# SyncE's transfers in the attention edge stage: node rows stored in the middle of the next group, loads paced by the copies of v

## The chip, the cores and the metric

One Trainium2 chip, one of its cores. The metric is the device time of one execution in microseconds (us), of the kernel before the median of 3 runs. The engines are TensorE (PE, with its weight loads as PEld), VectorE (DVE), ScalarE (ACT), GpSimd (POOL) and SyncE (SP), which here only issues DMAs.

## The reference

Two graph layers over 50,000 nodes of 128 features and 50,000 edges sorted by destination. The change touches the attention stage of the first:

```python
h = jnp.maximum(_layernorm(x, axis=-1), 0.0)
# transformer_conv on layer_norm(h): 4 heads of 32
q, k, v = (h @ Wq.T + bq), (h @ Wk.T + bk), (h @ Wv.T + bv)
e = edge_attr @ We.T
k_j = k[src] + e;  v_j = v[src] + e
alpha = jnp.einsum('ehc,ehc->eh', q[dst], k_j) / np.sqrt(C)
a = jnp.exp(alpha - segment_max(alpha, dst)[dst])
out = segment_sum(a / segment_sum(a, dst)[dst] * v_j, dst)
skip = h @ Wskip.T + bskip        # for each node
```

A gate from `out` and `skip`, a feed-forward layer and a second, simpler convolution follow; they stay as they are.

## The kernel before

The kernel is a row of stages. An earlier stage has written the normalized node rows to `z_table` in HBM. The attention edge stage (its phase opens at L654) takes 49 groups of 1024 edges, each as G = 8 tiles of 128, in four parts u = 0 to 3 of two tiles. Beside the edges of group g it also works on the 1024 nodes of group g: their skip projection, their normalized rows h, and x with a bias added go side by side into `node_sb` and from there into `node_table` (1540 KB a group), which a later stage reads.

Every engine runs the same pipeline of depth 2 (`pipeline`, L60 on): one call of its `half(new, old)` does the new group and finishes the old one. Buffers that cross engines have two slots, taken in turn by groups. What each engine does in a half:

- POOL (`gather_ends`, L238 to L246): for each part four indirect DMAs, two of z rows by source into `zs` and two by destination into `zd`, 16 a group. The gather of a part waits until PE has transposed the part eight before it.
- PE (L809 to L992): `turn_ea`; for each part `turn` (transposes of zs and zd, L841), `turn_nodes`, `project` (q, k and v, L844 to L860), `count`, and `skips` (L822, matmul L827), which waits for the copy of v of the same part, as both use the bank p_v; `add_up` sums the old group's messages.
- ACT (L994 to L1093), strictly in this order at the start of a half: `copy_z` 0, the exponentials of the old group, `copy_nodes` 0, `copy_z` 1, `keep_h` 0 (L1017), `copy_v` 0 (L1003). `keep_h` writes h into `node_sb`; its first part waits for the load of `xe` and for `skip_out[slot]`, the semaphore of the DMA that stored this slot of `node_sb` two groups earlier (L1021). `copy_v` of part u increments `v_copied`. `copy_sums` writes the summed rows of the old group into `rows_sb`.
- DVE (L1096 to L1181): `scan` of the old group, `compare` (which needs `dst_sb`, L1112), then for each part `score`, `message`, `count` and `add_b2` (also into `node_sb`, with the same wait for `skip_out`, L1131).
- SP (L741 to L798): its pipeline has depth 3, `half(ahead, new, old)`. While the compute engines are in the half of group `new`, it issues in this order: zn and xe of the group ahead, the destination ids and the two penalty rows of `new`, and, after it has waited for the last sums of `old`, the rows of `old` (L777) and then the node rows of `old` (L787). The node rows of `old` were complete at the end of the half before. SP's waits block all that stands behind them in its program.

After the last group the carried sums are joined across tiles (`join`), which needs the rows stored last.

Of the kernel before, what the change touches and what calls it, by code (L numbers as in the profile page):

```python
# [33 lines left out]
P = 128  # L34
D = 128
H = 4
# [3 lines left out]
G = 8  # L40
GR = G * P
# [14 lines left out]
def at_least(eng, sem, value):  # L56

    if isinstance(value, int) and value <= 0:
        return
    eng.wait_ge(sem, value)  # L60


def hold(eng, sem):


    eng.sem_inc(sem, 1)  # L66
# [56 lines left out]
def build(nc, x, src, dst, ea, ln1g, ln1b, wq, bq, wk, bk, wv, bv, we, wskip, bskip, wbeta,  # L123
          ln2g, ln2b, w1, b1, w2, b2, wl, bl, out):
    N, E = x.shape[0], src.shape[0]
    NGN = -(-N // GR)
    NGE = -(-E // GR)
    TE, EP = NGE * G, NGE * GR
    HI = N // P + 1
    RB = max(r for r in range(1, P + 1) if TE % r == 0)  # L130
    NB = TE // RB
# [4 lines left out]
    def first_row(g):  # L136
        return N - GR if isinstance(g, int) and g == NGN - 1 else g * GR
# [7 lines left out]
    dst16 = dram("dst16", [EP], U16)  # L145
    pen_f = dram("pen_f", [EP])
    pen_b = dram("pen_b", [EP])
    through_d = dram("through_d", [TE])
    z_table = dram("z_table", [N + 1, D])
    rows0 = dram("rows0", [EP + 1, ROW0])  # L150
    rows1 = dram("rows1", [EP + 1, ROW1])
    node_table = dram("node_table", [N, NODE])
# [5 lines left out]
    with ExitStack() as top:  # L158
# [28 lines left out]
        held = sem("held")  # L187
# [60 lines left out]
        with phase() as (ctx, t, s):  # L248
# [207 lines left out]
            with block:  # L456
                @block.sync
                def _(sp):
                    nodes_a_sync(sp)

                    sp.wait_ge(rows_set, 3)
                    for table, rows in ((dst16, d16), (pen_f, pf), (pen_b, pb)):
                        sp.dma_start(table.rearrange("(b r e) -> r b e", b=NB, r=RB), rows[:]).then_inc(rows_out, 16)
                    sp.wait_ge(thr_set, 1)
                    for b in range(NB):
                        sp.dma_start(through_d[b * RB:(b + 1) * RB].unsqueeze(1), thr[:, b:b + 1]).then_inc(thr_out, 16)
                    sp.wait_ge(thr_out, 16 * NB)
                    sp.dma_start(through[:], through_d.unsqueeze(0).broadcast_to([P, TE])).then_inc(thr_in, 16)
                    sp.wait_ge(thr_in, 16)
                    sp.wait_ge(rows_out, 48)  # L470
# [183 lines left out]
        with phase(early, sum(gathered, [])) as (ctx, t, s):  # L654
# [8 lines left out]
            penf_sb, penb_sb = t("penf_sb", [G * H, 2, P]), t("penb_sb", [G * H, 2, P])  # L663
            dst_sb = t("dst_sb", [P, 2, GR], U16)
# [5 lines left out]
            rows_sb = t("rows_sb", [P, 2, G, ROW0])  # L670
# [4 lines left out]
            zn, zn_t = t("zn", [P, 2, G, D]), t("zn_t", [P, 2, 2, P])  # L675
            node_sb = t("node_sb", [P, 2, G, NODE])
            xe, norm_e = t("xe", [P, 2, G, D]), t("norm_e", [P, 2, 2, G])
            xe_in = [s(f"e0_xe_in{a}") for a in range(2)]
            norm_set, h_kept, xb_kept = s("norm_set"), s("h_kept"), s("xb_kept")
            p_alpha, p_back, p_ea = p_small[0:G * H, 0:P], p_small[:, P:P + 2 * G * H], p_small[:, 256:256 + P]  # L680

            dst_in, pen_in, stored = ([s(f"{n}{a}") for a in range(2)] for n in ("e0_dst_in", "e0_pen_in", "e0_stored"))
            turned, z_copied, projected, valued, q_ready, scored, v_copied = (s(n) for n in ("turned", "z_copied", "projected", "valued", "q_ready", "scored", "v_copied"))
            meta_ready, ea_turned, ea_ready, alpha_ready, alpha_turned = (s(n) for n in ("meta_ready", "ea_turned", "ea_ready", "alpha_ready", "alpha_turned"))
            scanned, weighted, back_turned, weights_ready = (s(n) for n in ("scanned", "weighted", "back_turned", "weights_ready"))
# [40 lines left out]
            with block:  # L726
# [12 lines left out]

                @block.sync  # L740
                def _(sp):  # L741
                    def half(ahead, new, old):
                        if ahead:
                            g, slot, use = ahead
                            at_least(sp, node_turned, 4 * (g - 1))
                            hold(sp, held)
                            rows = z_table[bass.ds(first_row(g), GR), :].rearrange("(p t) d -> p t d", t=G)
                            sp.dma_start(zn[:, slot], rows).then_inc(zn_in[slot], 16)
                            at_least(sp, h_kept, 4 * (g - 1))
                            at_least(sp, xb_kept, 4 * (g - 1))  # L750
                            hold(sp, held)
                            rows = x[bass.ds(first_row(g), GR), :].rearrange("(p t) d -> p t d", t=G)
                            sp.dma_start(xe[:, slot], rows).then_inc(xe_in[slot], 16)
                        if new:
                            g, slot, use = new
                            at_least(sp, same_ready, 4 * (g - 1))
                            hold(sp, held)
                            sp.dma_start(dst_sb[:, slot], dst16[bass.ds(g * GR, GR)].unsqueeze(0).broadcast_to([P, GR])).then_inc(dst_in[slot], 16)
                            at_least(sp, scanned, 3 * (g - 1))
                            hold(sp, held)  # L760
                            for to, of in ((penf_sb, pen_f), (penb_sb, pen_b)):
                                rows = of[bass.ds(g * GR, GR)].rearrange("(t e) -> t e", t=G).unsqueeze(1).broadcast_to([G, H, P])
                                sp.dma_start(to[:, slot], rows).then_inc(pen_in[slot], 16)
                        if old:
                            g, slot, use = old
                            late = isinstance(g, int) and g >= NGE - 2
                            if isinstance(g, int) and g == NGE - 2:
                                load_ends(sp)
                            sp.wait_ge(sums_copied, 4 * g + 4)
                            hold(sp, held)  # L770
                            if late:
                                sp.wait_ge(weights_ready, 2 * g + 2)
                                top = RB - G * (NGE - g)
                                for home, at in ((last_r, P - 1), (first_r, 0)):
                                    sp.dma_start(home[top:top + G, NB - 1, :], rows_sb[at:at + 1, slot]).then_inc(new_ends_in, 16)
                            rows = rows0[bass.ds(g * GR, GR), :].rearrange("(t p) c -> p t c", p=P)
                            sp.dma_start(rows, rows_sb[:, slot]).then_inc(stored[slot], 16)  # L777
                            if isinstance(g, int) and g == NGN - 1:

                                sp.wait_ge(skip_out[1 - slot], 16 * ((g - 1) // 2 + 1))  # L780
                            sp.wait_ge(skip_kept, 4 * g + 4)
                            sp.wait_ge(h_kept, 4 * g + 4)
                            hold(sp, held)
                            sp.wait_ge(xb_kept, 4 * g + 4)
                            hold(sp, held)
                            rows = node_table[bass.ds(first_row(g), GR), :].rearrange("(p t) d -> p t d", t=G)
                            sp.dma_start(rows, node_sb[:, slot]).then_inc(skip_out[slot], 16)  # L787
                    def load_ends(sp):
                        for n in range(2):
                            sp.wait_ge(stored[n], 16 * ((NGE - 1 - n) // 2))  # L790
                        whole, rest = (NB - 1) * RB * P, (TE - 2 * G) * P
                        for home, at in ((last_r, P - 1), (first_r, 0)):
                            ends = rows0[0:whole, :].rearrange("(b r e) c -> r b e c", b=NB - 1, r=RB)[:, :, at, :]
                            sp.dma_start(home[:, 0:NB - 1, :], ends).then_inc(old_ends_in, 16)
                            ends = rows0[whole:rest, :].rearrange("(r e) c -> r e c", e=P)[:, at, :]
                            sp.dma_start(home[0:RB - 2 * G, NB - 1, :], ends).then_inc(old_ends_in, 16)

                    pipeline(sp, NGE, 3, half)  # L798
                    sp.wait_ge(rows_set, HB)
                    for b in range(HB):  # L800
                        n = min(P, HI - b * P)
                        sp.dma_start(node_row_d[b * P * P:(b * P + n) * P].rearrange("(h l) -> h l", l=P), row_i[0:n, b, :]).then_inc(at_rows_out, 16)
                    sp.wait_ge(at_rows_out, 16 * HB)
                    load_table(sp, node_row_d, node_row, at_rows_in)
                    for n in range(2):
                        sp.wait_ge(stored[n], 16 * ((NGE - n + 1) // 2))
                        sp.wait_ge(skip_out[n], 16 * ((NGE - n + 1) // 2))
# [463 lines left out]
        with phase(bridge, [fixed, at_rows_in, at_rows_out]) as (ctx, t, s):  # L1271
            ps = lambda name: ctx.enter_context(nc.psum_tensor(name, [P, 512], F32))
            WAYS = 4
            node_sb = t("node_b", [P, WAYS, G, NODE])
# [611 lines left out]
```

## Time and profile before

| | us |
|---|---|
| median of 3 runs (3539.97 to 3544.64) | 3540.98 |
| the profiled execution | 3542.35 |
| its span, first to last instruction | 3540.6 |

| engine | busy us | share of the span |
|---|---|---|
| PE | 2264.9 | 64% |
| DVE | 2215.8 | 63% |
| ACT | 1735.6 | 49% |
| POOL | 2330.3 | 66% |

The mean granted TensorE clock is 0.813 of full speed. The page also cuts the span into 40 equal slices of 88.5 us and gives each a digit for the busy tenths. The attention edge stage is roughly slices 4 to 19:

```
PE   0004777777777777775699999998334333555554
DVE  8995555555555555555799999997111111778777
ACT  7993444444444444443587787777111111443433
POOL 6776655555555555551777777774777775777776
PEclk9998888888888888887899999999565555555656
DMA  6554545544554454454666667773566675466776
```

Such shares are means over a stage. What a change in it is worth can't be read from them, only from which wait ends last at each step. In the timeline rows further down the columns are: start, duration, engine, line, operation, output<-input, the count of merged instructions, and in brackets the idle time of that engine just before and what ended it.

### The profile page before, as it was taken

The page shows a single profiled execution, that of the slowest core. Times are in us where ns is not written, and L with a number is a line of the kernel's source. Part 1 is how long each engine was busy: PE and PEld are TensorE (multiplying, and loading weights), DVE is VectorE, ACT ScalarE, POOL GpSimd, SP SyncE. Part 2 cuts the span into 40 slices and gives each one's busy share as a digit, 9 for nine tenths or more (in the row PEclk, how much of TensorE's full clock was granted, in tenths as well). Part 3 has the DMA queues.
Part 4 walks back from the last instruction along what each step waited for, and adds up shares of the span by engine and source line. Part 5 has one row for each costly group of instructions (what it writes and reads, how often), then busy time and mean ns, then how long its engine had stood idle before and what let it go on. Part 6 is the DMA issues. An engine that isn't in the chain of part 4 may idle for free. (4 is left out here: it accounts for less than half of the span.)

```text
span 3540.6 us, 56223 instructions
## 1 busy us (share of the span) xinstructions
PE 2264.9 (64%) x13632; PEld 1924.5 (54%) x13632; DVE 2215.8 (63%) x8819; ACT 1735.6 (49%) x4322; POOL 2330.3 (66%) x2380
## 2 busy tenths in 40 slices
PE   0004777777777777775699999998334333555554
PEld 0003776777677767774477777776333332444444
DVE  8995555555555555555799999997111111778777
ACT  7993444444444444443587787777111111443433
POOL 6776655555555555551777777774777775777776
PEclk9998888888888888887899999999565555555656
DMA  6554545544554454454666667773566675466776
GB/s 208 193 188 122 166 157 180 175 158 158 186 170 158 162 193 159 158 172 140 194 212 212 199 209 216 203 206 105 120 132 130 132 134 113 131 157 146 147 153 124
DMA packets 275115, 582.04 MB, mean 164 GB/s; under 512 B 58940, under 2 KB 167881, under 8 KB 262425
## 3 DMA queue, kind: packets, MB, share of 16 engines
q1 hardware_dynamic: 211214, 446.21, 38.9%
q0 software_dynamic: 63424, 133.57, 18.7%
q10 hardware_dynamic: 378, 1.26, 0.1%
q14 instruction: 75, 0.61, 0.1%
q8 instruction: 24, 0.39, 0.0%
HBM read 344.67 MB, written 237.56 MB: 164 GB/s over the span
## 5 line engine op out<-in xcount | busy, mean ns | idle before, releaser
L244 POOL DMA_INDIRECT zs<-z_table,src_col x392 | 373.8, 954 | 430.9 <-PE p_tr L841 332.9
L1775 POOL DMA_INDIRECT aggc<-rows,node_row x392 | 397.0, 1013 | 128.6 <-issue 128.3
L1359 POOL DMA_INDIRECT agg<-rows,at_n x392 | 399.1, 1018 | 114.5 <-issue 113.6
L1614 POOL DMA_INDIRECT h2s<-h_table,src_col x392 | 372.2, 950 | 129.4 <-issue 112.9
L244 POOL DMA_INDIRECT zd<-z_table,dst_col x392 | 373.1, 952 | 125.4 <-issue 124.8
L1695 PE MATMUL p_sum<-h2s,same 128*128 128x129 f32 x784 | 203.5, 435 | 309.2 <-DMA h2s<-h_table,src_col 250.8
L1412 PEld LDWEIGHTS p_f<-w_t,act 128*128 128x128 f32 x3136 | 357.9, 192 | 23.4 <-issue 23.4
L1403 PE MATMUL p_f<-z_t,w_t 128*128 128x512 f32 x784 | 349.8, 599 | 15.6 <-ACT z_t L1439 15.6
L1412 PE MATMUL p_f<-w_t,act 128*128 128x128 f32 x3136 | 358.1, 275 | 0.0
L1695 PEld LDWEIGHTS p_sum<-h2s,same 128*128 128x128 f32 x784 | 172.5, 320 | 340.1 <-issue 296.8
L1671 DVE TENSOR_SCALAR same<-dst_sb,dst_g 128x128 f32<-128x128 uint16 x392 | 83.4, 303 | 400.3 <-DMA dst_sb<-dst 347.7
L827 PE MATMUL p_v<-wsk_t,zn_t 128*128 128x129 f32 x784 | 151.4, 324 | 255.7 <-issue 255.7
L1023 ACT ACTIVATE node_sb<-xe,norm_e 128x128 f32<-128x128 f32 x392 | 170.7, 486 | 267.2 <-DMA node_table<-node_sb 267.2
L1726 ACT ACTIVATE rows_sb<-p_sum 128x258 f32<-128x258 f32 x196 | 75.6, 386 | 428.6 <-PE p_sum L1695 415.9
L1443 ACT ACTIVATE act<-p_f,b_col 128x512 f32<-128x512 f32 x392 | 267.5, 683 | 23.3 <-PE p_f L1403 9.9
L1793 ACT ACTIVATE h2c<-x1c,normc 128x128 f32<-128x128 f32 x392 | 155.9, 480 | 245.2 <-DVE dinv_g L1833 219.0
L827 PEld LDWEIGHTS p_v<-wsk_t,zn_t 128*128 128x128 f32 x784 | 121.9, 222 | 260.8 <-issue 260.8
L1403 PEld LDWEIGHTS p_f<-z_t,w_t 128*128 128x128 f32 x784 | 145.4, 190 | 191.1 <-issue 162.8
L1104 DVE TENSOR_TENSOR q_sb<-p_qk,bq_row 128x256 f32<-128x256 f32 x196 | 83.3, 425 | 264.7 <-PE p_qk L852 264.7
L1813 PE MATMUL p_mt<-ident,mixed 128*128 128x128 f32 x392 | 90.3, 407 | 210.9 <-DVE mixed L1839 210.9
L1819 PE MATMUL p_w<-wl_t,m_t 128*128 128x128 f32 x784 | 181.8, 426 | 58.9 <-DVE total L1848 58.9
L1819 PEld LDWEIGHTS p_w<-wl_t,m_t 128*128 128x128 f32 x784 | 169.8, 329 | 76.1 <-ACT m_t L1800 71.8
(312 smaller groups left out, 6508.5 us busy)
## 6 DMA issues: line engine op xcount, KB each, us to landing
node_table<-node_sb SPq DMA_DIRECT2D x49, 1540.0 KB, 7.9
node_b<-node_table SPq DMA_DIRECT2D x49, 1540.0 KB, 6.8
rows<-rows_sb SPq DMA_DIRECT2D x49, 576.0 KB
h_table<-h2b SPq DMA_DIRECT2D x49, 516.0 KB, 2.7
rows<-rows_sb SPq DMA_DIRECT2D x49, 516.0 KB, 5.9
xa<-in_x_dram SPq DMA_DIRECT2D x49, 512.0 KB, 3.8
z_table<-za SPq DMA_DIRECT2D x49, 512.0 KB, 2.9
zn<-z_table SPq DMA_DIRECT2D x49, 512.0 KB, 8.4
```

The lines of the kernel that those rows point to most:

```text
L244: pool.indirect_dma_start(out=to[:, slot, k], out_offset=None, in_=z_table, in_offset=bass.IndirectOffsetOnAxis(ap=col[:, g * G + k:g * G ...
L827: last = t_.matmul(p_skip[:, k * (D + 1):(k + 1) * (D + 1)], zn_t[:, n % 2, k], wsk_t[:], start=True, stop=True)
L1023: last = a.activation(node_sb[:, slot, k, D + 1:2 * D + 1], xe[:, slot, k], ACT.Relu, bias=norm_e[:, slot, 1, k:k + 1], scale=norm_e[:, sl ...
L1359: pool.indirect_dma_start(out=agg[:, ring, k], out_offset=None, in_=rows0, in_offset=bass.IndirectOffsetOnAxis(ap=at_n[:, ring, k:k + 1], ...
L1403: t_.matmul(p_f1[c][:, :], w1_t[:, c * P:(c + 1) * P], z2_t[:, q].rearrange("p a b -> p (a b)"), start=True, stop=True).then_inc(S["f1_don ...
L1412: last = t_.matmul(p_f2[q][:, k * D:(k + 1) * D], act1[:, q, c, k * P:(k + 1) * P], w2_t[:, c], start=(c == 0), stop=(c == 3))
L1443: a.activation(act1[:, q, c], p_f1[c][:, :], ACT.Relu, bias=b1_col[:, c:c + 1]).then_inc(S["f1_copied"], 1)
L1614: pool.indirect_dma_start(out=h2s[:, slot, k], out_offset=None, in_=h2_table, in_offset=bass.IndirectOffsetOnAxis(ap=src_col[:, g * G + k: ...
L1695: last = nc.tensor.matmul(p_sum[u][:, j * ROW1:(j + 1) * ROW1], same[:, slot, 2 * u + j], h2s[:, slot, 2 * u + j], start=True, stop=True)
L1775: pool.indirect_dma_start(out=agg[:, slot, k], out_offset=None, in_=rows1, in_offset=bass.IndirectOffsetOnAxis(ap=node_row[:, g, k:k + 1], ...
L1793: last = a.activation(h2[:, slot % 2, k], x1_sb[:, slot, k], ACT.Relu, bias=norm[:, slot, 1, k:k + 1], scale=norm[:, slot, 0, k:k + 1])
L1819: last = t_.matmul(p_w[q][:, k * D:(k + 1) * D], m_t[:, q, k], wl_t[:], start=True, stop=True)
```

## The change

Only the SP program of the attention edge stage changes; the other engines' instructions are the same. The body of `half` is split into functions with the same waits and the same DMAs, and called in a new order, with three new waits on `v_copied`:

1. zn of the group ahead, then the penalty rows of the new group;
2. after the first copy of v of the new group: the node rows of the old group;
3. after the second: xe of the group ahead;
4. after the third: the destination ids of the new group;
5. after the last sums of the old group: the rows of the old group.

For the last group the node rows now go out ahead of its summed rows. The core of the diff:

```diff
                     def half(ahead, new, old):
                         if ahead:
-                            (zn of the group ahead, then its xe)
+                            load_nodes(*ahead)
+                        if new:
+                            load_pens(*new)
+                            if old:
+                                sp.wait_ge(v_copied, 4 * new[0] + 1)
+                                hold(sp, held)
+                        if old:
+                            store_nodes(*old)
+                        if new and old and ahead:
+                            sp.wait_ge(v_copied, 4 * new[0] + 2)
+                            hold(sp, held)
+                        if ahead:
+                            load_x(*ahead)
                         if new:
-                            (destination ids, then the penalty rows)
+                            if old:
+                                sp.wait_ge(v_copied, 4 * new[0] + 3)
+                                hold(sp, held)
+                            load_ids(*new)
                         if old:
-                            (wait for the sums, rows of old, then node rows of old)
+                            store_rows(*old)
```

and of the new functions the two that hold the stores:

```diff
+                    def store_nodes(g, slot, use):
+                        if isinstance(g, int) and g == NGN - 1:
+                            sp.wait_ge(skip_out[1 - slot], 16 * ((g - 1) // 2 + 1))
+                        sp.wait_ge(skip_kept, 4 * g + 4)
+                        sp.wait_ge(h_kept, 4 * g + 4)
+                        hold(sp, held)
+                        sp.wait_ge(xb_kept, 4 * g + 4)
+                        hold(sp, held)
+                        rows = node_table[bass.ds(first_row(g), GR), :].rearrange("(p t) d -> p t d", t=G)
+                        sp.dma_start(rows, node_sb[:, slot]).then_inc(skip_out[slot], 16)
+
+                    def store_rows(g, slot, use):
+                        late = isinstance(g, int) and g >= NGE - 2
+                        if isinstance(g, int) and g == NGE - 2:
+                            load_ends(sp)
+                        sp.wait_ge(sums_copied, 4 * g + 4)
+                        hold(sp, held)
...
+                        rows = rows0[bass.ds(g * GR, GR), :].rearrange("(t p) c -> p t c", p=P)
+                        sp.dma_start(rows, rows_sb[:, slot]).then_inc(stored[slot], 16)
```

## Rows read from the trace of the kernel before

**Rows 1.** Busy us by engine, granted clock, DMA share: the attention edge stage.
```profile
core 0: us, PE busy (x) PEld busy (x) DVE busy (x) ACT busy (x) POOL busy (x), PEclk, DMA share, GB/s
...
308.90:1650.60 1341.70, 1023.64 (x7265) 950.83 (x7265) 719.03 (x2666) 586.13 (x1570) 735.24 (x772) 0.87 0.50 165
```

**Rows 2.** Waits in 300 to 1650 us: total us, times, longest.
```profile
POOL zs L244 <- PE p_tr L841: 332.9, 125, 4.5
ACT node_sb L1023 <- DMA node_table<-node_sb: 267.2, 47, 7.2
...
PE p_v L827 <- issue: 255.7, 51, 6.7
```

**Rows 3.** Timeline of ACT, 1021 to 1029 us.
```profile
1026.75 0.88 ACT L1023 ACTIVATE node_sb<-xe,norm_e 128x128 f32<-128x128 f32 x2 [5.41 <-DMA node_table<-node_sb]
1027.54 0.37 ACT L1006 ACTIVATE v_sb<-p_v 128x264 f32<-128x264 f32 x1
```

**Rows 4.** Timeline of all engines, 1000 to 1030 us.
```profile
1007.48 0.39 ACT L1006 ACTIVATE v_sb<-p_v 128x264 f32<-128x264 f32 x1 [2.67 <-PE p_v L859]
...
1011.66 0.39 ACT L1006 ACTIVATE v_sb<-p_v 128x264 f32<-128x264 f32 x1 [0.96 <-PE p_v L859]
...
1017.72 0.30 PE L834 MATMUL p_small<-ident,metag 128*128 128x128 f32 x1
...
1018.85 0.34 SPq L787 DMA_DIRECT2D node_table<-node_sb  x1
...
1019.42 0.94 POOL L244 DMA_INDIRECT zs<-z_table,src_col  x1 [4.53 <-PE p_tr L841]
```

**Rows 5.** DMA issues of the whole span: KB each, median us to landing.
```profile
node_table<-node_sb SPq DMA_DIRECT2D x49, 1540.0 KB, 7.9
...
xe<-in_x_dram SPq DMA_DIRECT2D x49, 512.0 KB, 9.4
...
agg<-rows,at_n POOLq DMA_INDIRECT x392, 4.0
```

**Rows 6.** PE's `turn_ea` (L834): ns min/median/max, first and last start.
```profile
L834 PE MATMUL p_small<-ident,metag x49: 272/300/448, 325.6 to 1613.0; 128*128 128x128 f32 x49
```

**Rows 7.** Shorter stretches of the stage; columns as in rows 1.
```profile
346.10:365.00 18.90, 18.05 (x148) 16.65 (x149) 14.78 (x55) 11.60 (x31) 14.33 (x16) 1.00 0.31 95
1000.90:1008.00 7.10, 7.07 (x37) 7.02 (x37) 3.94 (x16) 2.65 (x8) 4.12 (x6) 0.58 0.48 162
1008.00:1012.20 4.20, 4.20 (x39) 4.12 (x37) 2.82 (x11) 2.80 (x7) 2.73 (x3) 1.00 0.17 47
992.00:1004.00 12.00, 6.57 (x43) 6.12 (x43) 4.88 (x17) 3.99 (x13) 7.65 (x8) 0.83 0.99 337
```

**Rows 8.** Timeline of PE, 300 to 372 us: starts of halves 1 and 2.
```profile
346.10 0.30 PE L834 MATMUL p_small<-ident,metag 128*128 128x128 f32 x1 [0.87 <-DVE lohig L1162]
...
365.01 0.30 PE L834 MATMUL p_small<-ident,metag 128*128 128x128 f32 x1
```

**Rows 9.** Timeline of DVE, 1019 to 1021.5 us: the first compare.
```profile
1020.29 0.48 DVE L1117 TENSOR_SCALAR same<-dst_sb,metag 128x128 f32<-128x128 uint16 x2
```

**Rows 10.** Landing of the 49 loads of ids (L758).
```profile
DMA to landing us min/median/max: 3.9/9.3/10.5
```

**Rows 11.** Timeline of POOL, 300 to 420 us: gathers 1, 31 and 45 in the stage.
```profile
308.92 0.94 POOL L244 DMA_INDIRECT zs<-z_table,src_col  x1 [4.53 <-issue]
...
346.56 0.94 POOL L244 DMA_INDIRECT zs<-z_table,src_col  x1 [0.30 <-issue]
...
364.57 0.95 POOL L244 DMA_INDIRECT zs<-z_table,src_col  x1 [0.30 <-issue]
```

**Rows 12.** Gathers of L244 in the stage: ns min/median/max.
```profile
L244 POOL DMA_INDIRECT zs<-z_table,src_col x388: 938/944/1125, 299.6 to 1582.6; - x194
```

**Rows 13.** Timeline of PE: the last part of group 48 is transposed.
```profile
1630.18 0.38 PE L841 MATMUL p_tr<-ident,zs 128*128 128x128 f32 x2
```

**Rows 14.** Timeline of SP: the last store of summed rows.
```profile
1650.60 0.45 SPq L777 DMA_DIRECT2D rows<-rows_sb  x1
```

More of the change, by code:

```diff
@@ L741, in _, with load_nodes, load_x @@
                 def _(sp):
+                    def load_nodes(g, slot, use):
+                        at_least(sp, node_turned, 4 * (g - 1))
+                        hold(sp, held)
+                        rows = z_table[bass.ds(first_row(g), GR), :].rearrange("(p t) d -> p t d", t=G)
+                        sp.dma_start(zn[:, slot], rows).then_inc(zn_in[slot], 16)
+                    def load_x(g, slot, use):
+                        at_least(sp, h_kept, 4 * (g - 1))
+                        at_least(sp, xb_kept, 4 * (g - 1))
+                        hold(sp, held)
+                        rows = x[bass.ds(first_row(g), GR), :].rearrange("(p t) d -> p t d", t=G)
+                        sp.dma_start(xe[:, slot], rows).then_inc(xe_in[slot], 16)
@@ new lines, in load_ids, with load_pens @@
+                    def load_ids(g, slot, use):
+                        at_least(sp, same_ready, 4 * (g - 1))
+                        hold(sp, held)
+                        sp.dma_start(dst_sb[:, slot], dst16[bass.ds(g * GR, GR)].unsqueeze(0).broadcast_to([P, GR])).then_inc(dst_in[slot], 16)
+                    def load_pens(g, slot, use):
+                        at_least(sp, scanned, 3 * (g - 1))
+                        hold(sp, held)
+                        for to, of in ((penf_sb, pen_f), (penb_sb, pen_b)):
+                            rows = of[bass.ds(g * GR, GR)].rearrange("(t e) -> t e", t=G).unsqueeze(1).broadcast_to([G, H, P])
+                            sp.dma_start(to[:, slot], rows).then_inc(pen_in[slot], 16)
@@ new lines, in store_rows @@
+                    def store_rows(g, slot, use):
[3 more added lines that the diff above has]
+                        sp.wait_ge(sums_copied, 4 * g + 4)
+                        hold(sp, held)
+                        if late:
+                            sp.wait_ge(weights_ready, 2 * g + 2)
+                            top = RB - G * (NGE - g)
+                            for home, at in ((last_r, P - 1), (first_r, 0)):
+                                sp.dma_start(home[top:top + G, NB - 1, :], rows_sb[at:at + 1, slot]).then_inc(new_ends_in, 16)
+                        rows = rows0[bass.ds(g * GR, GR), :].rearrange("(t p) c -> p t c", p=P)
+                        sp.dma_start(rows, rows_sb[:, slot]).then_inc(stored[slot], 16)
@@ L742, in half @@
                     def half(ahead, new, old):
                         if ahead:
-                            g, slot, use = ahead
-                            at_least(sp, node_turned, 4 * (g - 1))
-                            hold(sp, held)
-                            rows = z_table[bass.ds(first_row(g), GR), :].rearrange("(p t) d -> p t d", t=G)
-                            sp.dma_start(zn[:, slot], rows).then_inc(zn_in[slot], 16)
-                            at_least(sp, h_kept, 4 * (g - 1))
@@ L750, in half @@
[L750 to L753, printed above, removed]
-                        if new:
[L755 to L763, printed above, removed]
@@ L764, in half @@
-                        if old:
[L765 to L787, printed above, removed]
@@ new lines, in half @@
+                            load_nodes(*ahead)
[3 more added lines that the diff above has]
+                                sp.wait_ge(v_copied, 4 * new[0] + 1)
+                                hold(sp, held)
+                        if old:
+                            store_nodes(*old)
+                        if new and old and ahead:
+                            sp.wait_ge(v_copied, 4 * new[0] + 2)
+                            hold(sp, held)
@@ L788, in load_ends @@
+                        if ahead:
+                            load_x(*ahead)
+                        if new:
+                            if old:
+                                sp.wait_ge(v_copied, 4 * new[0] + 3)
+                                hold(sp, held)
+                            load_ids(*new)
+                        if old:
+                            store_rows(*old)
                     def load_ends(sp):
```

## The prediction

> **What bounds the kernel now.** I read in this order: the span by stretches, to find the stage; who waited for whom in it; one group's order of time; then the DMA issues. The stage that the change touches runs from 308.9 to 1650.6 us, 1341.7 of 3540.6 us [rows 1]. In it no engine is full: PE is busy 1023.6, GpSimd (POOL) 735.2. The waits say why [rows 2]: ScalarE (ACT) stood 267.2 us, 47 times, before `keep_h` (L1023) for the DMA that stores node_sb; PE stood 255.7 us before `skips` (L827); POOL 332.9 us for PE's transposes (L841). These are one chain and must not be added. In one group ACT sits idle 5.41 us until 1026.75, waiting for the store [rows 3]; `copy_v` (L1006) is behind `keep_h` on ACT, and PE's `skips` needs it, so PE stands for as long; POOL, at most eight parts ahead of PE, stops in turn (4.53 us before its gather at 1019.42) [rows 4]. The store itself is issued at 1018.85 [rows 4], at the end of SyncE's (SP's) step, though its data was complete a whole half earlier, and lands 7.9 us later in the median [rows 5]. A half is one call of `half` on the compute engines; 48 of them span 325.6 to 1613.0 us at PE's `turn_ea`, so 26.82 us each [rows 6].
>
> **What the stall costs.** It costs twice. Besides the 5.4 us, PE's granted clock falls behind it: the part from 1000.9 to 1008.0 took 7.1 us at a granted 0.58 (mostly the 1.2 GHz level), the next one, of the same work, 4.2 us at 1.00 (2.4 GHz) [rows 7]. So 5.4 + 2.9 = 8.3 us. The trace also holds one half with full work and no stall, since the first slots were free: 346.10 to 365.01, 18.9 us, clock 1.00 [rows 7, 8]. 18.9 + 8.3 = 27.2 against 26.82 measured: the account closes.
>
> **The change, part by part.**
> - The node store moves from the end of SP's step to just after the first v copy of the next group. In the half that starts at 1017.72 [rows 4], ACT reached `keep_h` at 1026.75 - 5.41 = 1021.34, 3.6 us in, and the copy ended at 1027.91 [rows 3], which is 4.8 us in without the 5.41. With halves of 20.5 us (below) the next need of the slot is 20.5 + 3.6 - 4.8 = 19 us after the issue, for a store of 7.9 us. The stall goes. I count no remainder.
> - The load of xe moves behind the second v copy (1007.87, the end of the instruction at 1007.48). The next need of xe is the next `keep_h`, at 1021.34: 13.5 us for a landing of 9.4 [rows 3 to 5]. Cost nothing; if that cover were gone it would be the same wait on ACT again.
> - The load of destination ids moves behind the third copy (which ended at 1012.05) and is needed by `compare` at 1020.29 [rows 4, 9]: 8.2 us against 9.3 in the median [rows 10]. This is the tightest. Its 9.3 was measured behind the store, zn and xe, in a stretch where the DMA engines are 0.99 busy; between 1008.0 and 1012.2 they are at 0.17 [rows 7]. Now only xe (512 KB) was queued 4.2 us ahead. Bounds: 0 to 9.3 - 8.2 = 1.1 us per half; nothing can be gained here. I take 0, as even 1.1 is less than the room that the next limit leaves (20.5 - 18.9 = 1.6).
> - The penalty loads stay behind zn, only earlier by two DMAs; the rows store stays at the end with the same wait. Zn is still issued first. Cost nothing.
> - Three waits on v_copied per step are new on SP. Behind them are queued xe, the ids, the rows store and the next zn; the rows store waits for the last sums anyway, which come after the last v copy, so nothing is delayed to beyond where the list above has it. SP has no compute.
> - At the end of the stage the last node store comes before the last rows store instead of 0.7 us behind: nothing, what follows hangs on the rows.
>
> **What is late next.** PE alone would give halves of 18.9 us. POOL can't: it issues 16 gathers a group. While it ran freely beside a fully working VectorE (DVE), 14 intervals from 346.56 to 364.57 took 18.01 us, 1.286 each [rows 11]; the shortest gather, 0.938, with its gap of 0.30 gives 1.24, the median 0.944 gives 1.247 [rows 12]. DVE was busy 14.78 of 18.9 us there (0.78) [rows 7]; in a half of 20.5 us the same work is 0.72, so I take 1.247 + 0.039 x 0.72/0.78 = 1.283, and 16 x 1.283 = 20.5 us a group. PE would wait 1.6 us a half, for the gather of the fourth part.
> The Trainium skill ("SBUF — State Buffer", the box on DVE blocking DMA) says that a VectorE instruction in a two-port mode locks GpSimd out, which then can't write its DMA descriptors; this speaks against a change that makes POOL the pacer beside a busier DVE. The rows show such a cost only at up to 1.125 - 0.938 = 0.19 us on a gather; its full price is a rival below.
>
> **The sum.** First gather in the stage at 308.92 [rows 11], 772 in it [rows 1]: the last starts at 308.92 + 771 x 1.283 = 1298.1. It lands 4.0 us later (the indirect gathers into agg, the nearest with a landing) [rows 5]: 1302.1. In the kernel before, the transpose that takes the last part began at 1630.18 and the last rows store was issued at 1650.60 [rows 13, 14], 20.4 us with no stall within. New end 1322.5, saved 328.1. The profiled execution took 3542.35 us (span 3540.6), 1.4 above the median 3540.98; 3540.98 - 328.1 = 3212.9, said 3213. What follows the stage is shifted, not changed. Ends: at 1.247 a gather 3185; PE as the only limit would be 47 x 7.9 = 371 us, which POOL forbids.
>
> **Rivals.**
> 1. PE's clock stays a cost. The wait for a gather is once a half, 1.6 us, longer if store and gathers collide. If PE falls to 1.2 GHz for a part in each half, the half is 18.9 + 2.9 = 21.8: half 48 starts at 325.6 + 20.5 + 47 x 21.8 = 1370.7 in place of 1613.0, 3299. For: the drop behind each idle stretch of 5 us. Against: the free half, with 0.87 us idle just ahead of it [rows 8], was granted 1.00, and a PE that lags gets its gathers early, so the wait goes away by itself.
> 2. A load takes the store's place (ids or xe late). At the ids' longest landing [rows 10] they come 10.5 - 8.2 = 2.3 us late, and a half becomes 18.9 + 2.3 = 21.2: half 48 starts at 346.1 + 47 x 21.2 = 1342.5, 3271. For: only 8.2 us of room. Against: the DMA engines idle at that time.
> 3. DVE locks POOL out. As a mechanism of this kernel: every gather at the longest seen, 1.125 + 0.30 = 1.425, ends the stage 218.6 us early: 3322. Against: 0.944 is the median beside all kinds of DVE work. By the Trainium skill ("SBUF — State Buffer", the same box) a gather that meets such a VectorE instruction waits for its end.
> 4. The change doesn't do what it says: the store still ends last before `keep_h`, because zn's load and the gathers hold it up. It would need a landing above 19 us against 7.9; then 3541, no difference.
> 5. Slower: PE waits in short pieces for each gather and its clock never comes back to 2.4 GHz. Place: every part of every half; price 2.9 us a part, a half of 18.9 + 4 x 2.9 = 30.5 us, 47 x 3.7 = 173 us more: 3714. It decides from (26.82 - 18.9) / 2.9 = 2.7 slow parts of four. Against it: PE would be busy 18 of 20.5 us, and is granted 1.00 in the half where it is busy 18.05 of 18.9 [rows 7].
>
> **How the numbers follow.** POOL paces, 3180 to 3240: 0.62. Rival 1: 0.13. Rival 2: 0.10. Rival 3: 0.04. No difference: 0.04. Slower: 0.04. A gain smaller than all these: 0.03. The range reaches from 1.247 a gather to just past rivals 1 and 2, 3180 to 3305, and holds 0.85. Beyond 0.2% (7 us), about what a measurement can tell here: faster 0.92, within 0.04, slower 0.04.
>
> **What would show it.** ACT's wait at L1023 for the node store gone; SP's issue at the node store's line right behind the first v copy; PE's `turn_ea` 20.5 us apart in the late groups; POOL's wait for L841 near nothing, all its gaps 0.30; PE's new idle time at L841, released by a gather; clock above 0.95 in the stage. Wrong would be: the ids' DMA as releaser of DVE at L1117, xe's as that of ACT, or a clock below 0.9 with halves over 21.5 us.

## The result, and the profile after

The changed kernel takes 3198.26 us (median of 8 runs, 3195.86 to 3200.11), the kernel before in as many runs 3540.99: a ratio of 0.9025, with a 95% interval of 0.9016 to 0.9035. That is 343 us less; forecast were 328 less, 3213 us in a range of 3180 to 3305. The profiled execution has a span of 3195.8 us, 344.8 less than before.

The page of the changed kernel, three of the lines with 40 equal slices of its span (79.9 us each); the edge stage is now roughly slices 4 to 16:

```profile
PE   0001899999999999389999999963444443555554
...
PEclk9998999999999999699999999985555555656555
DMA  6555577776766676556666777726666663567776
```

In the edge stage PE goes from sevens mostly to nines and its clock digit from 8 to 9. The stage by itself (busy us by engine, granted clock, DMA share, GB/s), from the same start to its new last rows store:

```profile
308.90:1308.00 999.10, 903.24 (x7265) 823.91 (x7265) 725.16 (x2666) 588.30 (x1570) 738.19 (x771) 0.99 0.68 223
```

Against [rows 1] the instruction counts of PE, DVE and ACT are the same and the stage is 343 us shorter. PE's busy time fell from 1023.6 to 903.2 us for the same 7265 matmuls, as the granted clock rose from 0.87 to 0.99. That is 120 us; the rest of the gain is idle time that PE no longer has.

The waits of PE and POOL in the stage (total us, times, longest):

```profile
PE p_sum L905 <- ACT rows_sb L1056: 27.8, 48, 0.6
PE p_tr L868 <- DMA zd<-z_table,dst_col: 27.2, 23, 2.5
```

```profile
POOL zd L244 <- issue: 117.6, 386, 0.3
POOL zs L244 <- issue: 115.0, 365, 4.1
POOL zs L244 <- PE p_tr L868: 6.7, 22, 0.3
```

The waits of [rows 2] are gone: ACT no longer waits for the node store at all, PE no longer before `skips`, and POOL's 332.9 us for PE are 6.7 in 22 pieces of at most 0.3 us, the gap that POOL leaves between any two gathers. PE has a new wait, for the gather by destination before the transposes, 23 times. Its first one is this:

```profile
701.35 0.44 PE L868 MATMUL p_tr<-ident,zs 128*128 128x128 f32 x2 [1.48 <-DMA zd<-z_table,dst_col]
```

POOL starts well ahead of PE, and up to there PE runs at its own pace: the 18 halves from 345.83 to 689.73 us take 19.1 us each, while POOL needs 20.2 for its 16 gathers (below), so PE catches up. From 701 us on the lead of POOL is used up, and PE waits for a gather in nearly three of four halves. One half in the timeline of all engines:

```profile
791.03 0.30 PE L861 MATMUL p_small<-ident,metag 128*128 128x128 f32 x1
...
792.06 0.34 SPq L746 DMA_DIRECT2D zn<-z_table  x1
...
794.50 0.86 ACT L1050 ACTIVATE node_sb<-xe,norm_e 128x128 f32<-128x128 f32 x2
...
795.71 0.39 ACT L1033 ACTIVATE v_sb<-p_v 128x264 f32<-128x264 f32 x1 [0.34 <-PE p_v L886]
...
796.57 0.36 SPq L776 DMA_DIRECT2D node_table<-node_sb  x1
...
800.53 0.34 SPq L753 DMA_DIRECT2D xe<-in_x_dram  x1
...
802.61 0.44 PE L868 MATMUL p_tr<-ident,zs 128*128 128x128 f32 x2 [1.32 <-DMA zd<-z_table,dst_col]
...
806.31 0.33 SPq L758 DMA_DIRECT2D dst_sb<-dst  x1
```

`keep_h` follows its predecessor without a gap, 3.5 us into the half; `copy_v` 0 ends at 796.10 and SP issues the node store 0.5 us later. PE's only long gap of the stretch is 1.32 us, before the transposes of the fourth part.

The gathers of the stage (busy us, mean ns, then idle before), their first and last in it, and PE's `turn_ea` (L861), first and last start:

```profile
L244 POOL DMA_INDIRECT zs<-z_table,src_col x386 | 370.2, 959 | 121.4 <-issue 114.7 <-PE p_tr L868 6.7
L244 POOL DMA_INDIRECT zd<-z_table,dst_col x386 | 368.9, 956 | 117.6 <-issue 117.0 <-PE p_tr L868 0.6
```

```profile
307.69 0.94 POOL L244 DMA_INDIRECT zs<-z_table,src_col  x1 [4.08 <-issue]
```

```profile
1280.76 1.03 POOL L244 DMA_INDIRECT zd<-z_table,dst_col  x1 [0.30 <-issue]
```

```profile
L861 PE MATMUL p_small<-ident,metag x49: 272/300/447, 325.4 to 1275.2; 128*128 128x128 f32 x49
```

```profile
1287.71 0.44 PE L868 MATMUL p_tr<-ident,zs 128*128 128x128 f32 x2 [2.50 <-DMA zd<-z_table,dst_col]
```

```profile
1308.42 0.44 SPq L790 DMA_DIRECT2D rows<-rows_sb  x1
```

So the gathers are (1280.76 - 307.69) / 771 = 1.262 us apart, without a break, and 16 of them are 20.2 us. The 48 halves take 19.79 us in the mean; the 24 from 791.03 to 1275.2 take 20.2, POOL's pace. POOL's row of gathers has no break in it from the start, and so it sets the end of the stage, although PE waits for it only in the second part.

### The profile page after: what moved, and what is told of

Same layout as the page of the kernel before. It is cut to its first block and busy times, and to the rows that moved or that the text cites. A ratio compares the mean times of both kernels' runs of the same rounds, so it can differ in the third digit from the quotient of the medians.

```text
span 3195.8 us, 56476 instructions
## 1 busy us (share of the span) xinstructions
PE 2145.7 (67%) x13632; PEld 1797.0 (56%) x13632; DVE 2223.2 (70%) x8819; ACT 1738.4 (54%) x4322; POOL 2332.4 (73%) x2380
## 5 line engine op out<-in xcount | busy, mean ns | idle before, releaser
L244 POOL DMA_INDIRECT zs<-z_table,src_col x392 | 376.2, 960 | 130.7 <-issue 116.2
L244 POOL DMA_INDIRECT zd<-z_table,dst_col x392 | 374.7, 956 | 119.5 <-issue 118.9
L1840 PEld LDWEIGHTS p_mt<-ident,mixed 128*128 128x128 f32 x392 | 71.2, 209 | 222.0 <-DVE mixed L1866 181.3
L1460 ACT ACTIVATE z<-x_l,norm 128x128 f32<-128x128 f32 x343 | 137.4, 481 | 90.6 <-DVE norm L1575 90.6
```

The source lines that it names most:

```text
L244: pool.indirect_dma_start(out=to[:, slot, k], out_offset=None, in_=z_table, in_offset=bass.IndirectOffsetOnAxis(ap=col[:, g * G + k:g * G ...
L1460: last = a.activation(z2[:, k], x_l[:, slot, k], ACT.Identity, bias=norm2[:, slot, 1, k:k + 1], scale=norm2[:, slot, 0, k:k + 1])
L1840: last = t_.transpose(p_mt[q][:, k * P:(k + 1) * P], mixed[:, 4 * q + k], ident[:])
```

## The experiments

Each is compared with the kernel before on its own chip by the ratio; the changed kernel's is 0.9025. Nine of them belong to two questions: which part of the change works, and whether POOL is the limit. The others try the prices of the clock and of DVE.

**The node store alone.** All loads in one burst as before, only the store moved (here and below the diffs leave out the `hold` line behind each wait):

```diff
 if ahead:
     load_nodes(*ahead)
+    load_x(*ahead)
 if new:
+    load_ids(*new)
     load_pens(*new)
     if old:
         sp.wait_ge(v_copied, 4 * new[0] + 1)
 if old:
     store_nodes(*old)
-if new and old and ahead:
-    sp.wait_ge(v_copied, 4 * new[0] + 2)
-if ahead:
-    load_x(*ahead)
-if new:
-    if old:
-        sp.wait_ge(v_copied, 4 * new[0] + 3)
-    load_ids(*new)
-if old:
     store_rows(*old)
```

> Only the node store is moved (zn, xe, ids and penalties in one burst at the start of SP's step as before, then the wait for the first copy of v, the node store, and the rows store at the end). Theory (the store's landing before keep_h was the whole stall, and POOL's gathers at 1.262 us each pace what is left): ACT's wait for the node store is 0, PE's turn_ea is about 20.2 us apart in late groups, about 3198 us, within 7 us of the changed kernel. Rival (the spreading of the loads over the half is needed, as the burst delays the gathers or the store): halves of 21 to 23 us, 3235 to 3330 us, with DMA as releaser of ACT or PE.

Measured: 3207.42 us, ratio 0.9030 (0.8989 to 0.9071). PE's last `turn_ea` starts within 3 us of the changed kernel's:

```profile
L852 PE MATMUL p_small<-ident,metag x49: 273/300/446, 323.8 to 1277.9; 128*128 128x128 f32 x49
```

The store's place alone brings the whole gain, within what these runs can tell (the intervals are some 14 us to either side); the theory holds and the rival falls.

**The loads alone.** The loads paced, the node store back at the end:

```diff
-if old:
-    store_nodes(*old)
 ...
 if old:
     store_rows(*old)
+    store_nodes(*old)
```

> Only the loads are reordered and paced by the copies of v; the node store stays last in SP's step. Theory: the stall before keep_h stays, as the store is issued at the same place; with nothing in front but the rows store it lands little sooner. ACT waits some 4 to 5.5 us, 47 times; 3500 to 3541 us. Rival (the queue of loads right behind the store stretches its landing, and so pacing them is half of the gain): the wait falls below 2.5 us a half, the clock stays up, under 3400 us.

Measured: 3526.22 us, ratio 0.9940 (0.9913 to 0.9967), 19 us less than the kernel before beside it. The wait is still there (waits of the stage):

```profile
ACT node_sb L1049 <- DMA node_table<-node_sb: 260.9, 47, 6.6
```

260.9 in place of 267.2 us, so the theory holds. The kernel is 0.3 to 0.9% faster all the same. That pacing the loads is the cause is not shown: the edit with more gathers below has nothing to do with the loads, and makes the kernel before faster by about as much. Once the store is early, pacing brings nothing that these runs can tell.

The page of this kernel has one more thing to say. SP issues xe and the ids at other places here, so that only zn and the two small penalty loads follow the store. Its median landing is the same as before:

```profile
node_table<-node_sb SPq DMA_DIRECT2D x49, 1540.0 KB, 7.9
```

**No pacing.** The new order without the three waits on v_copied:

```diff
-        sp.wait_ge(v_copied, 4 * new[0] + 1)
-        sp.wait_ge(v_copied, 4 * new[0] + 2)
-        sp.wait_ge(v_copied, 4 * new[0] + 3)
```

> The changed kernel's order without the three waits on v_copied: zn, penalties, node store, xe, ids back to back, rows store at the end. Theory: the node store is issued some 3 us into the half and has over 19 us; POOL paces, 3198 us within 7. Rival (the burst in one piece starves the gathers that pace): PE waits longer at the fourth part, clock below 0.95, 3220 to 3300 us.

Measured: 3206.16 us, ratio 0.9036 (0.8995 to 0.9077); the gathers end at the same time (last start 1280.0), and the clock in the stage is 0.99. Same as the changed kernel: a burst in one piece does not starve the gathers, and the three new waits are not needed for the gain.

**The store later.** Behind the third copy of v, with xe behind the first and the ids behind the second; and behind the fourth:

```diff
-        sp.wait_ge(v_copied, 4 * new[0] + 3)
+        sp.wait_ge(v_copied, 4 * new[0] + 4)
 if old:
     store_nodes(*old)
```

> The changed kernel with the node store behind the third copy of v (xe behind the first, ids behind the second). That copy ends some 15 us into a half of 20.2, and keep_h needs the slot 3.5 us into the next: 8.7 us for a store that landed in 7.9 us before. Theory (only the landing against this room counts): no wait or one under 1 us a half, which the room of PE (1.3 us a half) absorbs: 3198 to 3215 us. Rival (the store must come first, a later place brings the stall back): a wait of 2 us or more 47 times, halves of 21.5 us or more, over 3250 us.

Measured: 3207.85 us, ratio 0.9028 (0.8984 to 0.9072; its four runs spread from 3200 to 3236 us), no wait of ACT for the store.

> As with the store behind the third copy of v, but behind the fourth, which ends 5.5 us before the next keep_h (1015.8 to 1021.34 in the kernel before). Theory (only the landing against the room counts, and the early place has slack for it): the landing of 7.9 us misses it by 0.3 + 7.9 - 5.5 = 2.7 us, ACT waits for the node store again 47 times, halves of 19.0 + 2.7 = 21.7 us, half 48 starts near 346 + 47 x 21.7 = 1366, about 3290 us; if an idle time of 2.7 us is enough to bring PE's clock down too, 2.4 us a half more, about 3400 us. Rival (out of the burst the store lands much sooner than 7.9 us): wait under 1 us a half, 3200 to 3215 us.

Measured: 3203.70 us, ratio 0.9030 (0.9001 to 0.9058). Here the wait is at its edge. Timelines of SP and of ACT:

```profile
810.36 0.36 SPq L776 DMA_DIRECT2D node_table<-node_sb  x1
```

```profile
809.57 0.39 ACT L1032 ACTIVATE v_sb<-p_v 128x264 f32<-128x264 f32 x1 [1.12 <-PE p_v L885]
815.89 0.88 ACT L1049 ACTIVATE node_sb<-xe,norm_e 128x128 f32<-128x128 f32 x2 [0.50 <-DMA node_table<-node_sb]
```

The store is issued at 810.36 and has let go by 815.89: 5.5 us, not 7.9. The wait is 0.50 us here and 32.8 us over 47 halves, 0.7 each, which the room between PE's 19.0 and POOL's 20.2 us hides. The theory forecast 3290 us or more and missed, the rival's number holds. Landing against room is right in kind, but the landing of 7.9 us was that of the old place only. There the rows store (576 KB) was issued 0.8 us ahead of the node store (1018.08 and 1018.85 in the kernel before) and zn, xe, the ids and the penalties behind it; here the rows store follows the node store. The gathers aren't the reason: with half of them left out (the kernels of the next experiment) the median is 7.9 us at the old place, and at that of the changed kernel it is 5.6:

```profile
DMA to landing us min/median/max: 5.2/5.6/6.8
```

Nor are xe and the ids behind the store, as the loads alone showed. What is left is the rows store just ahead of it, or zn close behind it; no run tells the two apart. On the load of ids the place counts even more. Its row of DMA issues in this kernel has a median landing of 3.3 us, against 9.3 in [rows 10], where four transfers stood just ahead of it:

```profile
dst_sb<-dst SPq DMA_DIRECT2D x47, 256.0 KB, 3.3
```

So even the last copy of v is early enough. The kernel before had its store some 3 us behind that copy and behind the rows store, and that was too late: `keep_h` was ready at 1021.34, 2.5 us after the issue.

**Fewer gathers.** The gathers by destination left out, PE transposes the source rows twice; in the changed kernel and in the one before:

```diff
-for to, col in ((zs, src_col), (zd, dst_col)):
+for to, col in ((zs, src_col),):
...
-pe.wait_ge(gathered[slot][u], 64 * (use + 1))
+pe.wait_ge(gathered[slot][u], 32 * (use + 1))
-for j, z in enumerate((zs, zd)):
+for j, z in enumerate((zs, zs)):
```

> The changed kernel with the 392 gathers of z by destination left out; PE transposes the source rows in their place, so the work of PE, ACT and DVE is the same and the output is not the reference's. Theory (POOL's gathers are the pace): POOL needs 10.1 us a group, PE becomes the limit with the 18.9 us of the free half; half 48 starts at 346 + 47 x 18.9 = 1234 in place of 1275, about 41 us less: 3157 us. Rival (PE's own chain with ACT and DVE is already the limit at 19.4 us a half, as mean spacing of turn_ea in the changed kernel is (1275.2 - 325.4)/48 = 19.8): less than 15 us gained, 3183 us or more.

Measured: 3165.91 us, ratio 0.8937 (0.8920 to 0.8954), 31 us below the changed kernel by the ratios and 35.8 by the spans (3195.8 and 3160.0). `turn_ea` and POOL's wait:

```profile
L861 PE MATMUL p_small<-ident,metag x49: 272/300/448, 324.2 to 1238.1; 128*128 128x128 f32 x49
```

```profile
POOL zs L244 <- PE p_tr L868: 441.2, 135, 7.1
```

(1238.1 - 324.2) / 48 = 19.04 us a half: with half of the gathers PE is the limit, at 18.9 plus 0.1, and POOL waits for PE again. The gain is somewhat under the 41 us expected.

> The kernel before with the same gathers left out (output not the reference's). Theory (the store stall paces, POOL waits for PE): no gain beyond the last part's shorter landing, 3530 to 3541 us. Rival (the gathers load the DMA engines and lengthen the store's landing): the stall shortens by 1 us or more a half, below 3490 us.

Measured: 3537.77 us, ratio 0.9984 (0.9972 to 0.9995). As the theory has it: the pace of the kernel before hardly depends on its gathers.

**More gathers.** One gather more per part, into a buffer that nobody reads:

```diff
+pool.indirect_dma_start(out=zx[:, slot, u], out_offset=None, in_=z_table,
+                        in_offset=bass.IndirectOffsetOnAxis(ap=src_col[:, g * G + 2 * u:g * G + 2 * u + 1], axis=0)
+                        ).then_inc(gathered[slot][u], 16)
...
-pe.wait_ge(gathered[slot][u], 64 * (use + 1))
+pe.wait_ge(gathered[slot][u], 80 * (use + 1))
```

> The changed kernel with one more gather of the same rows per part into a buffer nobody reads, 5 in place of 4 on POOL: 196 more. Theory: each is on the path, 195 x 1.262 = 246 us more, 3444 us, halves of 25.2 us. Rival (POOL is only nearly the limit): under 200 us more.

Measured: 3448.97 us, ratio 0.9728 (0.9711 to 0.9744). From 0.9025 that is 0.0703 x 3541 = 249 us more, 1.27 us for each of 196. Expected were 246 us. Each gather is fully on the path, and with the experiment before this settles the limit.

> The kernel before with the same 196 gathers more. 20 x 1.262 = 25.2 us a group, under its halves of 26.82. Theory: hidden, 3541 to 3556 us, so that the change with this load on POOL would be worth only some 100 us. Rival (gathers pace or share the DMA engines with the store): 50 us more or over.

Measured: 3529.90 us, ratio 0.9964 (0.9951 to 0.9977): the gathers are hidden, as expected, but the time lies below the range of 3541 to 3556: the kernel is 13 us faster than the one before beside it. Its trace says where the gain is. Busy us of its edge stage, then two halves in a row:

```profile
325.00:1634.00 1309.00, 1008.77 (x7265) 936.45 (x7265) 721.90 (x2658) 587.13 (x1570) 910.58 (x955) 0.88 0.54 176
985.17:1012.71 27.54, 21.04 (x149) 19.57 (x149) 14.41 (x54) 11.98 (x33) 18.93 (x20) 0.88 0.54 178
1012.71:1038.14 25.43, 19.64 (x149) 18.14 (x149) 14.81 (x54) 11.99 (x32) 18.25 (x19) 0.93 0.57 184
```

The 48 halves of this kernel are 18.6 us shorter in all, and its 7265 matmuls took 1008.8 us in place of 1023.6 [rows 1], 15 us less. Among the stalled halves those of under 25.8 us, with a granted clock of 0.93 in the one shown, come 8 times here and 3 times in the kernel before. With the loads alone they come 7 times, in a kernel that is 19 us faster. Why they come more often is not known.

**The clock's share.** In the kernel before, 11 matmuls with no reader in the stall, so that PE is not idle there:

```diff
 pe.wait_ge(node_copied, 4 * g + n + 1)
+if n == 0:
+    for _ in range(11):
+        t_.matmul(p_tr[1][:, 2 * P:4 * P], ident[:], w1_t[:, 0:2 * P], start=True, stop=True)
 pe.wait_ge(v_copied, 4 * g + n + 1)
```

> The kernel before, with 11 matmuls (256 columns, float32, result read by nobody) on PE ahead of the first skips of each half, where PE otherwise stands still for 5.2 us; at 2.4 GHz they take about 4.8 us. Theory (the stall costs twice, 2.9 us of it as a half-speed part behind it): the store's stall stays, the clock stays at 1.00, each half loses 2.9 us: 47 x 2.9 = 136 us less, about 3405 us. Rival (the half-speed part is hidden behind something else, as the store is issued at a fixed place of the half and its landing rules): the clock rises, but the time falls by less than 40 us.

Measured: 3427.16 us, ratio 0.9659 (0.9630 to 0.9688), 119 us less where 136 were expected. The 22 records of L826 are the 11 matmuls. The timeline of PE, and the granted clock of one half (next to last three numbers: clock, DMA share, GB/s):

```profile
1012.47 5.02 PE L826 MATMUL p_tr<-w_t,ident 128*128 128x256 f32 x22
1017.79 0.68 PE L830 MATMUL p_v<-wsk_t,zn_t 128*128 128x129 f32 x4 [0.30 <-ACT v_sb L1009]
1022.00 0.66 PE L830 MATMUL p_v<-wsk_t,zn_t 128*128 128x129 f32 x4
```

```profile
1000.00:1026.00 26.00, 24.95 (x187) 22.47 (x186) 15.84 (x58) 12.61 (x35) 16.51 (x18) 1.00 0.54 178
```

ACT's wait for the store stays at 265.5 us, yet the part behind it now takes 4.2 us (1017.79 to 1022.00) at 1.00 in place of 7.1 at 0.58 [rows 7]. What it saves in a half has to be read from the halves that have a stall, since the added matmuls only cost time in the first two. `turn_ea` of the third half and its last start here:

```profile
371.21 0.27 PE L837 MATMUL p_small<-ident,metag 128*128 128x128 f32 x1
L837 PE MATMUL p_small<-ident,metag x49: 272/300/446, 323.9 to 1496.0; 128*128 128x128 f32 x49
```

(1496.0 - 371.2) / 46 = 24.45 us a half; in the kernel before the same 46 take (1613.0 - 365.0) / 46 = 27.13 [rows 6, 8]. So the clock is worth 2.7 us a stalled half, of the 8.2 us that lie between 27.13 and the free half's 18.9. The other 5.5 are the wait itself, 5.7 in the mean on ACT. The first two halves are 3.3 and 4.6 us longer than before: 46 x 2.7 - 7.9 = 115 us, close to the 119 measured. The theory holds, with 2.7 for its 2.9 us, and the rival (under 40 us) falls. Work with no use made the kernel before 3.4% faster.

**DVE and the gathers.** Two tries in the changed kernel, to find what makes some gathers 1.0 us and not 0.94. First without the comparisons for the degree counts, then without the addition into node_sb, each replaced by a memset of one column that signals, in the 44 groups of the loop (the first is shown; the second signals xb_kept):

```diff
+if not isinstance(g, int):
+    v.memset(spare[:], 0.0).then_inc(counted, 1)
+    return
```

> The changed kernel without most of DVE's is_lo and is_hi comparisons (L1151, L1152): the rolled-out first and last groups make them, the 44 in the loop don't, and a one-column memset signals in their place; the degree counts of the output are wrong by that. In the trace gathers that overlap L1152 take 0.972 to 0.983 us, the others 0.944. Theory (these DVE instructions lengthen POOL's gathers, and POOL is the pace): mean gather from 0.957 to about 0.947, 0.010 x 700 = 7 us less, 3191 us. Rival (the spread of gather times has nothing to do with DVE): mean stays 0.957 and the time within 3 us of the changed kernel.

Measured: the median 3538.29 us (ratio 0.9973, 0.9958 to 0.9988) says nothing on the question, which I had not foreseen: the degree counts feed the row indices of the stages behind, so the gathers there go to other rows. The time is lost behind the edge stage (from 1335 to 2400 us the DMA share is 0.88, and the gathers into agg land in 12.0 us in the median for 4.0 [rows 5]); that the other rows are the reason is argued only. The edge stage itself can be read. Busy us from 310 to 1270 us, this kernel, then the changed one:

```profile
310.00:1270.00 960.00, 871.13 (x7047) 795.60 (x7048) 548.07 (x2038) 568.00 (x1521) 728.09 (x762) 0.99 0.68 225
```

```profile
310.00:1270.00 960.00, 873.76 (x7047) 798.28 (x7048) 695.25 (x2560) 569.30 (x1521) 728.19 (x761) 0.99 0.69 225
```

DVE has 147 us less to do, and POOL makes 762 gathers in place of 761.

> The changed kernel without DVE's add of b2 to xe (L1159) in the 44 groups of the loop, a one-column memset signals in its place; that part of the node rows is stale, so the output is wrong in values, but no index depends on it. Theory (it is this instruction, with two operands in SBUF, that lengthens gathers: 0.977 us for those that overlap it, 0.943 for the others): mean interval of the gathers from 1.262 to 1.25, the last gather about 771 x 0.012 = 9 us earlier, 3189 us. Rival (the spread is not DVE's): interval 1.262 and the last gather within 2 us of 1280.8.

Measured: 3209.43 us, ratio 0.9050 (0.9013 to 0.9087), mean gather 0.957 us, last gather at 1280.5. Neither try moved the pace of the edge stage, and both rivals hold there. What lengthens single gathers stays open; neither of these two kinds of instruction does it alone.

## Why the prediction was right, and where it was off

The forecast of the likeliest case held: direction, mechanism and limit, 3213 against 3198 us. Of the terms of its sum the interval of the gathers was 16 us too long over the stage, and the last landing 3 us too short; the two point opposite ways. By its steps:

- What bounded the kernel: right. The store's place alone gives the whole gain, the loads alone go with 0.6% (0.3 to 0.9%), of which the cause is open.
- The stall costs twice: right in kind, shown by the matmuls in the stall. The second term, 2.9 us, was read from one part; over the stalled halves it is 2.7. With the mean wait of 267.2 / 47 = 5.7 the account is 18.9 + 5.7 + 2.7 = 27.3. It should have been held against 27.13, the mean of the stalled halves, and not 26.82, which counts the two free ones in. The forecast did not rest on it, as the new half was taken from the free one.
- The store's 19 us of room, no remainder: right, and with more to spare than I gave it: behind the fourth copy, with some 5 us of room, 0.7 us a half was left of the wait.
- xe and ids at no cost: right in the result. Why the ids looked tight: their 9.3 us and the store's 7.9 were landings right behind other transfers of SP, and away from them they are 3.3 and 5.5. For the ids the prediction named that as an argument, and it should have given it more than a sentence, for rival 2 rested on the 10.5.
- PE alone at 18.9 us a half: 19.04, where POOL has half of its gathers. PE's wait for the fourth part, 1.6 us in each half, was 0.8 to 1.5 us in nearly three of four halves, and only from 701 us on.
- POOL the next limit: shown from both sides, 31 to 36 us less with fewer gathers (41 expected) and 249 more with more (246 expected).
- The sum, term by term, for the profiled execution: start of the gathers 307.69 for 308.92 (1.2 us earlier); interval 1.262 for 1.283, 771 times (16.2 earlier); from the last gather's start to its transpose 1287.71 - 1280.76 = 6.95 for 4.0 (3.0 later); from there to the last rows store 20.7 for 20.4 (0.3 later). Together 14.1 us earlier: 1308.4 for 1322.5. The term that missed most is the gather interval, scaled by DVE's busy share from 14 intervals of one half. The 44 intervals from 308.92 to 364.57, in the same [rows 11], give 1.265. DVE's busy share of the stage rose from 719.0 / 1341.7 = 0.54 to 725.2 / 999.1 = 0.73, and the mean gather only from 0.953 to 0.957 us; and two runs with less DVE work show no such dependence. The landing was borrowed from agg, gathers of another table in a stage of its own, and the nearest row was too short by 3 us.
- The rivals. PE's clock did not fall: PE's gaps of 0.2 to 1.5 us, and one of 2.5, left 0.99 in the stage. DVE did not lock POOL out: no gather took over 1.18 us, against a median of 0.944. The Trainium skill ("SBUF — State Buffer", the box on DVE blocking DMA) names copies of float32 within SBUF as VectorE instructions that keep GpSimd from writing its descriptors. No run here takes such copies out; the gather that starts at 790.11 us, beside three short ones of this stage, took 0.98 us.
- Slower was given 0.04; the measured ratio, 0.9025, is far from it.

## What to carry to other kernels

A wait at a buffer's reuse was set here by the place of the store in its queue: look for a store whose data was complete long before it is issued behind a later wait, and move it ahead of that wait. The other reordering of this change brought nothing that could be measured. Price such a stall with its share of clock, from the halves that have it, and find the next limit from a stretch of the same trace in which the stall happens to be absent: there it gave the half of PE and the pace of the gathers within 2%. Take a landing time only from a stretch with the same DMA traffic as the new place will have, above all with the same transfers just ahead in the queue.

## What the runs showed of the hardware that I had not expected

- 196 more gathers (64 KB each) made the kernel before 0.36% faster (0.9964, 0.9951 to 0.9977), halves of 26.43 for 26.82 us. PE's busy time for the same matmuls fell by 15 us, from 1023.6 to 1008.8: more of its halves are like the one of 25.43 us at a granted clock of 0.93, where its neighbour took 27.54 at 0.88. Why is open.
- The node store of 1540 KB let its slot go 5.5 us after issue with the rows store behind it, and 7.9 us in the median with the rows store 0.8 us ahead of it and zn 0.7 us behind. Taking xe and the ids from behind it changed nothing (7.9 us). The load of ids landed in 9.3 us behind four other transfers and in 3.3 us away from them.
- Gathers issued from GpSimd kept their pace through all of this: 1.262 us apart at a DMA share of 0.68 in the stage as at 0.49 in the first 95 us of it before the change.
